# Three chunks of Y written to two Gram banks of PSUM instead of the three-bank rotation, in a fused graph-attention and convolution block

## The chip, the cores and the metric

One core of one Trainium2 chip runs the whole kernel in one launch. The metric is the device time of that launch in microseconds; lower is better. All data are fp32.

## The reference

The reference works on x of shape (32, 256, 512) with a 256x256 adjacency. Cut to what matters:

```python
h  = relu(layernorm(x))
zl, zg, v = h @ W_lang.T, h @ W_grav.T, h @ W_V.T
A_l = relu(cosine(zl, zl)) * not_eye              # 256 x 256 for each batch element
A_g = exp(-|zg_i - zg_j|^2 / (2 sigma^2)) * not_eye
K   = w_l * rows_normalised(A_l * adj) + (1 - w_l) * rows_normalised(A_g * adj)
x   = x + (K @ v) @ W_O.T
h1  = relu(layernorm(x))
x   = x + (adj * adj).T @ h1 + bias
```

## The kernel before

**Tiling.** Batch elements are taken two at a time: 16 pairs, numbered 0 to 15 here. Pair 0 is written out by itself, pairs 1 to 14 are a hardware loop of seven turns with two pairs each, and pair 15 is written out again. A pair is 512 rows of h. The products with W_lang and W_grav are folded: the kernel forms a_form = W.T W once for each of the two ("lang", kind L, and "grav", kind G), then for each pair Y = a_form h, and the Gram matrices are h Y. W_V and W_O are folded into one matrix w_vo, which PE makes in pair 0 only.

**Precision.** Operands are split into a rounded part (`_hi`) and a rest (`_lo`), and products are made of two or three passes. Each PSUM result is therefore read twice: ScalarE rounds it into `_hi` (L487), then VectorE subtracts that from the bank for `_lo` (L650). A bank is free for the next product only when the VectorE step is done.

**Y.** `project_y` (L296) makes Y of a pair in eight chunks, L0 to L3 and G0 to G3. Each chunk is one PSUM bank of 128x512: four matmuls with the high part (L308) and j + 1 with the low part (L310), so that a chunk has 5, 6, 7 or 8 matmuls. Each matmul has a weight load of its own (row PEld).

**Banks.** PSUM has eight banks here: three in rotation (`ring` 0, 1, 2), four Gram banks (`gram[b][k]`, printed as gram00, gram01, gram10 and gram11 with their numbers) and `rows`. The list `PLACES` (L50 to L55) holds the order in which results of a pair go to the rotation, 21 places; the place modulo 3 is the bank, and `bank()` (L248) makes PE wait until the result three places earlier was read. While Y is formed, gram[0][1] and gram[1][1] hold nothing that is still needed: of the four, the turned chunks of h (`turn_h_chunk`) were in gram[0][0], gram[0][1] and gram[1][0] just before, and the mixed kernels K are turned in gram[0][0] and gram[1][0] between G2 and G3 (`turn_k`).

**Order of the work on PE around the change**, in pairs 1 to 14: L0, L1, L2, L3, G0, G1, G2, `turn_k` of the pair before (eight transposes, L365), G3, `attend` (four tiles of K v, here called A0 to A3, six matmuls each, L243), the Gram products (48 matmuls), the mirror transposes, the four tiles of h w_vo, the turned h of the next pair and the convolution of the pair before. In pair 0, PE makes the four tiles of w_vo (48 matmuls, L243) after G3, where later pairs have `turn_k` and `attend`; it waits there for `c_wo_lo`, the rest of W_O, made by VectorE (h1s_lo). Pair 15 has the Gram products of its first batch element straight after A0.

**Order on VectorE** (`kernel_and_y`): lo of L0, sum of the Gaussian kernel of batch element 0 of the pair before, lo of L1, the same sum for element 1, lo of L2 and L3, `mix` twice (L753, which releases `turn_k` through `k_ready`), lo of G0, G1 and G2, the lo of the turned kernels twice (`kT_lo`, which releases A0 and A2), lo of G3. In pair 0 VectorE has instead the rest of W_V (v_lo, four chunks in one instruction), small scalar steps, the rest of W_O (h1s_lo, the same size) and then lo of G0 to G3.

Of the kernel before, what the change touches and what calls it, by code (L numbers as in the profile page):

```python
# [18 lines left out]
def adjacency_block(nc, x, adj, w_lang_t, w_grav_t, w_v, w_o_t, gate_logit, log_sigma, bias, out):  # L19
    B, N, D = x.shape  # L20
    DC = D // P
# [9 lines left out]
    with ExitStack() as ctx:  # L31
# [13 lines left out]
        gram = [[ctx.enter_context(nc.psum_tensor(f"gram{b}{k}", [P, 2, N], F32)) for k in range(NC)] for b in range(GP)]  # L45
        flat = lambda bank: bank[:].rearrange("p k n -> p (k n)")
# [3 lines left out]
        PLACES = [(name, j) for name in ("yl_lo", "yg_lo", "x1_ready", "v_lo") for j in range(4)]  # L50
# [2 lines left out]

        H_TURNED = {0: (gram[0][0], 0), 1: (gram[0][1], 0), 3: (gram[1][0], 1)}
        PLACES += [place for place in TURNS_AND_OUTPUTS if place[0] != "hT_lo" or place[1] not in H_TURNED]  # L55
        assert len(PLACES) % 3 == 0

        def place_of(name, j):
            return PLACES.index((name, j))
# [68 lines left out]
        def after(eng, name, per, p, n):  # L128
            value = per * p + n
            if isinstance(value, int) and value <= 0:  # L130
                return
            eng.wait_ge(S[name], value)
# [16 lines left out]
        def ring_bank(name, j):  # L149
            if name == "hT_lo" and j in H_TURNED:  # L150
                return flat(H_TURNED[j][0])
            return ring[place_of(name, j) % 3][:]


# [4 lines left out]
        def low_place(kind, j):  # L159
# [10 lines left out]
            ("x1_ready", 3): (flat(gram[1][0]), ("kT_lo", GP, LAST, 2)),  # L170
            ("out_ready", 0): (flat(rows), ("kl_sum", C, LAST, C)),
            ("out_ready", 1): (ring_bank("out_ready", 1), ("out_ready", C, LAST, 2)),
            ("out_ready", 2): (flat(gram[0][1]), ("x1_ready", C, LAST, 1)),
            ("out_ready", 3): (flat(gram[1][1]), ("x1_ready", C, LAST, 2)),
# [5 lines left out]
        def result_bank(name, j, q):  # L180
            return LAST_BANKS[name, j][0] if is_last(q) else ring_bank(name, j)
# [57 lines left out]
        def _(pe):  # L239
# [8 lines left out]
            def bank(reader, j, p, prior=None):  # L248
                place = place_of(reader, j)
                name, j = PLACES[(place - 3) % len(PLACES)]  # L250

                ahead = {"hT_lo": 1, "x1_ready": -1}.get(name, 0)
                if prior is not None:
                    after(pe, *prior)
                else:
                    after(pe, name, 4, p + ahead - (place < 3), j + 1)
                return ring[place % 3][:]
# [38 lines left out]
            def project_y(p, kind, js=range(DC)):  # L296
                for j in js:
                    name = f"y{KIND[kind]}_lo"
                    dst = bank(name, j, p)
                    if kind == L and j == 0:  # L300
                        after(pe, "v_lo", C, p - 1, C)
                    if kind == L and j == 2:
                        after(pe, "hT_lo", DC, p, 3)
                    a_hi, a_lo = a_form[kind]
                    for t in range(DC):
                        if kind == L and j == 0:
                            after(pe, "hT_hi", DC, p, t + 1)
                        pe.matmul(dst, a_hi[:, t, j * P:(j + 1) * P], hT[0][:, t, :], start=(t == 0), stop=False)  # L308
                    for t in range(j + 1):
                        mm = pe.matmul(dst, a_lo[:, t, j * P:(j + 1) * P], hT[0][:, t, :], start=False, stop=(t == j))  # L310
                    mm.then_inc(S[f"mm_y{KIND[kind]}"], 1)
# [78 lines left out]

            def one_pair(p, par, first=False, passes=None):
                project_y(p, L)
                if first:
                    pe.wait_ge(S["c_inexact"], 1)
                    pe.matmul(flat(rows), ones_r[:], inexact, start=True, stop=True).then_inc(S["mm_inexact"], 1)
                    pe.wait_ge(S["a_g_lo"], DC)
                    pe.wait_ge(S["a_g_twice"], DC - 1)
                    project_y(p, G)
                    pe.wait_ge(S["c_wv_lo"], 1)
                    pe.wait_ge(S["c_wo_lo"], 1)  # L400
                    for j in range(DC):
                        dst = bank("x1_ready", j, p, ("c_vo_lo", 0, 0, 1) if j == 3 else None)
                        product(dst, lambda a, t: wv_s[a][:, t, j * P:(j + 1) * P], lambda b, t: wo_s[b][:, t, :], DC, "mm_wvo")
                else:
                    project_y(p, G, (0, 1, 2))
                    turn_k(p - 1)
                    project_y(p, G, (3,))
                    attend(p)
# [76 lines left out]
        def _(act):  # L485
# [3 lines left out]
            def split_hi(p, made, place, dst, done, js=range(4)):  # L489
                for j in js:  # L490
                    after(act, made, 4, p, j + 1)
                    round_hi(dst[:, j, :], ring_bank(place, j), done)
# [573 lines left out]
```

## Time and profile before

| what | us |
|---|---|
| time, median of 3 runs | 852.13 |
| lowest and highest run | 850.67, 854.17 |
| the profiled execution, its own time | 850.71 |
| its span (first to last instruction) | 849.0 |
| PE busy | 820.5 |
| PE weight loads busy | 674.3 |
| VectorE (DVE) busy | 614.8 |
| ScalarE (ACT) busy | 390.9 |
| GpSimd (POOL) busy | 254.4 |

The profile is one execution. "Busy" is time in which an instruction of that engine ran. Weight loads (PEld) run beside matmuls, so a wait of PE is best seen as idle time in front of a weight load. In a timeline, successive instructions of one form are merged: "x4" is four of them. A merged run of a given engine begins at the time in the first column and lasts as long as the second says; what stands in square brackets is the idle time of the engine ahead of it and who ended it.

### The profile page before, as it was taken

Reading aid. Unit: us, or ns where it says so; the run is one execution under the profiler, and the core shown is the slowest. Engines: PE = TensorE matmul, PEld = TensorE weight load, DVE = VectorE, ACT = ScalarE, POOL = GpSimd, SP = SyncE. Lnnn points to the kernel's source line nnn. Section 1 sums busy time; section 2 is a strip of 40 time slices with the busy share of each in tenths; the row PEclk is TensorE's granted clock in tenths of the full one; section 3 lists DMA queues with packets and bytes.
Section 4 is the critical chain, followed back from the end, with each engine's and each line's share of the span. In section 5 each row is a group of like instructions: output and inputs, shape, how many; then the busy total and the mean of one; then the engine's idle time right before and its main releaser. Section 6 shows DMA issues by size and latency. Waiting matters only on the chain.

```text
span 849.0 us, 12589 instructions
## 1 busy us (share of the span) xinstructions
PE 820.5 (97%) x3965; PEld 674.3 (79%) x3965; DVE 614.8 (72%) x1678; ACT 390.9 (46%) x693; POOL 254.4 (30%) x293
## 2 busy tenths in 40 slices
PE   6989999999999999999999999999999999999974
PEld 5868888888888888888888888887888888788853
DVE  4544868777786877778686777868687777868467
ACT  3634545344535544453544535363454445354142
POOL 1002043341415134231513333151523414161034
PEclk9999999999999999999999999999999999999988
DMA  8010002020030202002020201102020200201002
GB/s 270 2 51 25 26 0 100 1 75 25 0 99 0 99 0 99 0 25 74 0 99 0 99 0 55 44 0 99 0 99 0 84 15 10 89 0 50 1 1 100
DMA packets 24147, 38.53 MB, mean 45 GB/s; under 512 B 2304, under 2 KB 6656, under 8 KB 24128
## 3 DMA queue, kind: packets, MB, share of 16 engines
q1 hardware_dynamic: 23984, 38.02, 13.3%
q0 software_dynamic: 144, 0.26, 0.1%
q8 instruction: 11, 0.18, 0.1%
q14 instruction: 8, 0.07, 0.0%
HBM read 21.50 MB, written 16.78 MB: 45 GB/s over the span
## 4 chain that ended last, share of the span: by engine, by line
PE 84%; DVE 10%; ACT 3%; issue 2%; DMA 1%; SPq 0%; POOL 0%; DVEq 0%; POOLq 0%
PE ring L243 37%; PE gram L243 22%; PE ring L308 9%; PE ring L310 5%; PE gram L336 3%; DVE kernels L738 3%; DVE y_lo L650 3%; PE gram L293 2%; PE gram L365 2%; PE rows L343 2%; DVE c_degc_g L742 1%; ACT y_hi L487 1%; DMA x<-in_w_grav_t 1%; PE ring L293 1%; DVE c_inv_g L744 1%
## 5 line engine op out<-in xcount | busy, mean ns | idle before, releaser
L487 ACT ACTIVATE y_hi<-ring 128x512 fp32r<-128x512 f32 x131 | 76.1, 592 | 98.2 <-PE ring L310 96.5
L650 DVE TENSOR_TENSOR y_lo<-ring,y_hi 128x512 fp32r<-128x512 f32 x131 | 87.2, 686 | 43.7 <-ACT y_hi L487 43.7
L526 ACT ACTIVATE q_sb<-gram 128x512 f32<-128x512 f32 x64 | 38.0, 594 | 159.3 <-PE gram L243 159.3
L243 PE MATMUL ring<-w_vo_hi,hT_hi 128*128 128x512 f32 x256 | 105.1, 411 | 0.0
L243 PE MATMUL ring<-w_vo_half,hT_lo 128*128 128x512 f32 x256 | 100.4, 392 | 0.0
L243 PE MATMUL ring<-w_vo_lo,hT_hi 128*128 128x512 f32 x256 | 100.3, 392 | 0.0
L243 PE MATMUL gram<-y_hi,hT_hi 128*128 128x512 f32 x256 | 99.7, 389 | 0.1
L650 DVE TENSOR_TENSOR v_lo<-ring,v_hi 128x512 fp32r<-128x512 f32 x64 | 44.2, 690 | 76.6 <-ACT v_hi L487 76.6
L243 PE MATMUL gram<-y_hi,hT_lo 128*128 128x512 f32 x256 | 99.7, 389 | 0.0
L243 PE MATMUL gram<-y_lo,hT_hi 128*128 128x512 f32 x256 | 99.6, 389 | 0.0
L776 DVE SCALAR_TENSOR_TENSOR h1s_lo<-h,h1s_hi 128x512 fp32r<-128x512 f32 x64 | 45.4, 712 | 48.9 <-POOL h L190 48.6
L967 POOL TENSOR_SCALAR c_ve<-mv 128x4 f32<-128x4 f32 (+1 forms) x17 | 4.5, 264 | 253.7 <-DVE mv L683 253.7
L983 POOL TENSOR_TENSOR x<-x,bias_b 128x512 f32<-128x512 f32 x60 | 76.0, 1296 | 9.8 <-DVE h1s_lo L776 9.8
L308 PE MATMUL ring<-hT_hi,a_grav_hi 128*128 128x512 f32 x256 | 74.2, 411 | 4.1 <-DVE y_lo L650 2.7
L999 POOL COPY x<-x_in 128x512 f32<-128x512 f32 x60 | 41.0, 697 | 111.2 <-DMA out<-x 111.2
L308 PE MATMUL ring<-hT_hi,a_lang_hi 128*128 128x512 f32 x256 | 69.1, 391 | 1.6 <-ACT a_grav_hi L487 1.6
L190 POOL TENSOR_SCALAR h<-x,c_rs,c_nm 128x512 f32<-128x512 f32 x60 | 68.0, 1145 | 1.5 <-DVE c_nm L688 1.5
L487 ACT ACTIVATE v_hi<-ring 128x512 fp32r<-128x512 f32 x64 | 37.5, 585 | 65.0 <-PE ring L243 65.0
L308 PEld LDWEIGHTS ring<-hT_hi,a_grav_hi 128*128 128x128 f32 x256 | 44.8, 188 | 22.1 <-DVE y_lo L650 14.8
L308 PEld LDWEIGHTS ring<-hT_hi,a_lang_hi 128*128 128x128 f32 x256 | 47.9, 188 | 12.3 <-issue 1.8
L243 PEld LDWEIGHTS gram<-y_hi,hT_hi 128*128 128x128 f32 x256 | 48.0, 188 | 10.5 <-issue 0.5
L243 PEld LDWEIGHTS ring<-w_vo_half,hT_lo 128*128 128x128 f32 x256 | 48.0, 188 | 10.4
(168 smaller groups left out, 1833.6 us busy)
## 6 DMA issues: line engine op xcount, KB each, us to landing
x_in<-in_x SPq DMA_DIRECT2D x64, 256.0 KB, 2.9
out<-x SPq DMA_DIRECT2D x60, 256.0 KB, 2.0
kernels<-in_w_lang_t SPq DMA_DIRECT2D x4, 256.0 KB, 4.3
x<-in_w_grav_t SPq DMA_DIRECT2D x4, 256.0 KB, 8.1
x_in<-in_w_v SPq DMA_DIRECT2D x1, 1024.0 KB, 8.0
q_sb<-in_w_o_t SPq DMA_DIRECT2D x1, 1024.0 KB, 10.2
out<-x_in SPq DMA_DIRECT2D x4, 256.0 KB, 3.2
bias_b<-in_bias POOLq DMA_DIRECT2D x1, 256.0 KB, 7.7
```

Of the source, the lines that this page charges most:

```text
L190: eng.tensor_scalar(h[:, c, :], x1_of(q)[:, c, :], rs1[:, c:c + 1], nm1[:, c:c + 1], ALU.mult, ALU.add).then_inc(S["h1_f"], 1)
L243: mm = pe.matmul(dst, lhs(a, t), rhs(b, t), start=(t == 0 and (a, b) == passes[0]), stop=(t == terms - 1 and (a, b) == passes[-1]))
L293: mm = pe.transpose(dst[:, c * P:(c + 1) * P], h[:, c, j * P:(j + 1) * P], ident[:])
L308: pe.matmul(dst, a_hi[:, t, j * P:(j + 1) * P], hT[0][:, t, :], start=(t == 0), stop=False)
L310: mm = pe.matmul(dst, a_lo[:, t, j * P:(j + 1) * P], hT[0][:, t, :], start=False, stop=(t == j))
L336: mm = pe.matmul(gram[b][k][:, kind, j * P:(j + 1) * P], q_sb[:, NC * b + j, at:at + P], ident[:], is_transpose=True, start=False, stop=Tr ...
L487: act.activation(dst, src, ACT.Copy).then_inc(S[done], 1)
L526: act.activation(q_sb[:, c, :], GRAMS[c], ACT.Copy).then_inc(S["q_copied"], 1)
L650: dve.tensor_tensor(dst, src, f(hi), ALU.subtract).then_inc(S[done], 1)
L776: dve.scalar_tensor_tensor(out=h1s[1][:, c, :], in0=h[:, c, :], scalar=0.0, in1=f(h1s[0][:, c, :]), op0=ALU.max, op1=ALU.subtract).then_in ...
L983: pool.tensor_tensor(x1[:, c, :], x1[:, c, :], bias_b[:], ALU.add).then_inc(S["x1_bias"], 1)
L999: pool.tensor_copy(x1[:, c, :], x_in[par][:, c, :]).then_inc(S["x_moved"], 1)
```

## The change

L3 and G3 go to gram[1][1] and G1 goes to gram[0][1]. The three leave the list of places, which is now 18 long. In place of the wait of the rotation they wait: L3 for the fourth read of the turned h of this pair, G1 for the second, and G3 for the lo of L3. G0 and G2 keep to the rotation but change banks and predecessors: G0 now follows L0, G2 follows L1. Behind Y, A0 follows L2 (before G1), A1 follows G0 (before G2) and A2 follows G2 (before G3); from A0 on, every result has the bank that it had.

```diff
--- before.py
+++ after.py
@@ -53,6 +53,11 @@
 
         H_TURNED = {0: (gram[0][0], 0), 1: (gram[0][1], 0), 3: (gram[1][0], 1)}
         PLACES += [place for place in TURNS_AND_OUTPUTS if place[0] != "hT_lo" or place[1] not in H_TURNED]
+
+
+        Y_SPARE = {("yl_lo", 3): (gram[1][1], ("hT_lo", DC, 0, DC)), ("yg_lo", 1): (gram[0][1], ("hT_lo", DC, 0, 2)),
+                   ("yg_lo", 3): (gram[1][1], ("yl_lo", DC, 0, DC))}
+        PLACES = [place for place in PLACES if place not in Y_SPARE]
         assert len(PLACES) % 3 == 0
 
         def place_of(name, j):
@@ -149,6 +154,8 @@
         def ring_bank(name, j):
             if name == "hT_lo" and j in H_TURNED:
                 return flat(H_TURNED[j][0])
+            if (name, j) in Y_SPARE:
+                return flat(Y_SPARE[name, j][0])
             return ring[place_of(name, j) % 3][:]
 
 
@@ -296,7 +303,12 @@
             def project_y(p, kind, js=range(DC)):
                 for j in js:
                     name = f"y{KIND[kind]}_lo"
-                    dst = bank(name, j, p)
+                    if (name, j) in Y_SPARE:
+                        dst = ring_bank(name, j)
+                        reader, per, pair, n = Y_SPARE[name, j][1]
+                        after(pe, reader, per, p + pair, n)
+                    else:
+                        dst = bank(name, j, p)
                     if kind == L and j == 0:
                         after(pe, "v_lo", C, p - 1, C)
                     if kind == L and j == 2:
```

No instruction is added, taken away or moved on any engine: only banks and waits differ. On PE, in the second half of the loop's turn, the rows of L3, G0, G1 and G2 were (ring and gram with their bank's number; `yl_lo` and `yg_lo` count the lo parts of the L and G chunks that are done, `hT_lo` the turned h that are read):

```order
L308 MATMUL ring0<-hT_hi,a_lang_hi 128x512 [waits yl_lo]
L308 MATMUL ring0<-hT_hi,a_lang_hi 128x512 x3
L310 MATMUL ring0<-hT_hi,a_lang_lo 128x512 x4
L308 MATMUL ring1<-hT_hi,a_grav_hi 128x512 [waits yl_lo]
L308 MATMUL ring1<-hT_hi,a_grav_hi 128x512 x3
L310 MATMUL ring1<-hT_hi,a_grav_lo 128x512
L308 MATMUL ring2<-hT_hi,a_grav_hi 128x512 [waits yl_lo]
L308 MATMUL ring2<-hT_hi,a_grav_hi 128x512 x3
L310 MATMUL ring2<-hT_hi,a_grav_lo 128x512 x2
L308 MATMUL ring0<-hT_hi,a_grav_hi 128x512 [waits yl_lo]
L308 MATMUL ring0<-hT_hi,a_grav_hi 128x512 x3
L310 MATMUL ring0<-hT_hi,a_grav_lo 128x512 x3
```

and now are:

```order
L320 MATMUL gram11<-hT_hi,a_lang_hi 128x512 [waits hT_lo]
L320 MATMUL gram11<-hT_hi,a_lang_hi 128x512 x3
L322 MATMUL gram11<-hT_hi,a_lang_lo 128x512 x4
L320 MATMUL ring0<-hT_hi,a_grav_hi 128x512 [waits yl_lo]
L320 MATMUL ring0<-hT_hi,a_grav_hi 128x512 x3
L322 MATMUL ring0<-hT_hi,a_grav_lo 128x512
L320 MATMUL gram01<-hT_hi,a_grav_hi 128x512 [waits hT_lo]
L320 MATMUL gram01<-hT_hi,a_grav_hi 128x512 x3
L322 MATMUL gram01<-hT_hi,a_grav_lo 128x512 x2
L320 MATMUL ring1<-hT_hi,a_grav_hi 128x512 [waits yl_lo]
L320 MATMUL ring1<-hT_hi,a_grav_hi 128x512 x3
L322 MATMUL ring1<-hT_hi,a_grav_lo 128x512 x3
```

L3 and G1 write Gram banks and wait for hT_lo; G0 has ring0 instead of ring1, G2 ring1 instead of ring0, and G2 waits for an earlier lo of an L chunk than before.

The other place is pair 0, from G1 to the first matmul of w_vo. Before:

```order
L308 MATMUL ring2<-hT_hi,a_grav_hi 128x512 [waits yl_lo]
L308 MATMUL ring2<-hT_hi,a_grav_hi 128x512 x3
L310 MATMUL ring2<-hT_hi,a_grav_lo 128x512 x2
L308 MATMUL ring0<-hT_hi,a_grav_hi 128x512 [waits yl_lo]
L308 MATMUL ring0<-hT_hi,a_grav_hi 128x512 x3
L310 MATMUL ring0<-hT_hi,a_grav_lo 128x512 x3
L308 MATMUL ring1<-hT_hi,a_grav_hi 128x512 [waits yg_lo]
L308 MATMUL ring1<-hT_hi,a_grav_hi 128x512 x3
L310 MATMUL ring1<-hT_hi,a_grav_lo 128x512 x4
L243 MATMUL ring2<-h1s_hi,v_hi 128x512 [waits yg_lo,c_wo_lo,c_wv_lo]
```

Now:

```order
L320 MATMUL gram01<-hT_hi,a_grav_hi 128x512 [waits hT_lo]
L320 MATMUL gram01<-hT_hi,a_grav_hi 128x512 x3
L322 MATMUL gram01<-hT_hi,a_grav_lo 128x512 x2
L320 MATMUL ring1<-hT_hi,a_grav_hi 128x512 [waits yl_lo]
L320 MATMUL ring1<-hT_hi,a_grav_hi 128x512 x3
L322 MATMUL ring1<-hT_hi,a_grav_lo 128x512 x3
L320 MATMUL gram11<-hT_hi,a_grav_hi 128x512 [waits yl_lo]
L320 MATMUL gram11<-hT_hi,a_grav_hi 128x512 x3
L322 MATMUL gram11<-hT_hi,a_grav_lo 128x512 x4
L250 MATMUL ring2<-h1s_hi,v_hi 128x512 [waits yl_lo,c_wo_lo,c_wv_lo]
```

G3 waited for the lo of G0 and now waits for the lo of L3; the first tile of w_vo waited for the lo of G1 and now waits for the lo of L2, beside `c_wo_lo` as before. In the loop, G3 and A0 changed their waits in the same way, and A0 keeps its waits for `kT_lo` and `v_lo`.

## Rows read from the trace of the kernel before

**Rows 1.** The page, busy time of each engine: us, share of the span, instructions.

```profile
PE 820.5 (97%) x3965; PEld 674.3 (79%) x3965; DVE 614.8 (72%) x1678; ACT 390.9 (46%) x693; POOL 254.4 (30%) x293
```

**Rows 2.** Who waited for whom, whole span: us in total, times, longest us.

```profile
PEld ring L308 <- DVE y_lo L650: 14.8, 29, 2.5
```

**Rows 3.** Timeline of the weight loads, pair 8: start, us, engine, line, what, [idle before].

```profile
435.43 0.87 PEld L308 LDWEIGHTS ring<-hT_hi,a_grav_hi 128*128 128x128 f32 x4
...
437.05 0.77 PEld L308 LDWEIGHTS ring<-hT_hi,a_grav_hi 128*128 128x128 f32 x4 [0.53 <-DVE y_lo L650]
...
438.61 0.77 PEld L308 LDWEIGHTS ring<-hT_hi,a_grav_hi 128*128 128x128 f32 x4 [0.31 <-DVE y_lo L650]
...
440.11 1.02 PEld L365 LDWEIGHTS gram<-ident,kernels 128*128 128x128 f32 x8
...
442.83 0.19 PEld L243 LDWEIGHTS ring<-v_hi,kT_hi 128*128 128x128 f32 x1
```

**Rows 4.** Timeline of the weight loads, pair 1: G0 and A0.

```profile
95.40 0.87 PEld L308 LDWEIGHTS ring<-hT_hi,a_grav_hi 128*128 128x128 f32 x4
...
102.19 0.19 PEld L243 LDWEIGHTS ring<-v_hi,kT_hi 128*128 128x128 f32 x1
```

**Rows 5.** The same view, pair 2: its one wait, at G2.

```profile
146.21 0.76 PEld L308 LDWEIGHTS ring<-hT_hi,a_grav_hi 128*128 128x128 f32 x4 [0.23 <-DVE y_lo L650]
```

**Rows 6.** Timeline of VectorE, pair 8.

```profile
428.74 0.69 DVE L667 SCALAR_TENSOR_TENSOR hT_lo<-hT_hi,gram 128x512 fp32r<-128x512 f32 x1
...
436.31 0.68 DVE L650 TENSOR_TENSOR y_lo<-ring,y_hi 128x512 fp32r<-128x512 f32 x1
...
438.47 1.66 DVE L753 SCALAR_TENSOR_TENSOR kernels<-kernels,c_fac_l 128x256 f32<-128x256 f32 x4
440.05 1.88 DVE L650 TENSOR_TENSOR y_lo<-ring,y_hi 128x512 fp32r<-128x512 f32 x3
441.85 1.28 DVE L650 TENSOR_TENSOR kT_lo<-gram,kT_hi 128x512 fp32r<-128x512 f32 x2
```

**Rows 7.** Timeline of the weight loads, pair 0.

```profile
41.93 0.19 PEld L310 LDWEIGHTS ring<-hT_hi,a_grav_lo 128*128 128x128 f32 x1
43.18 0.77 PEld L308 LDWEIGHTS ring<-hT_hi,a_grav_hi 128*128 128x128 f32 x4 [1.06 <-DVE y_lo L650]
...
48.50 0.83 PEld L308 LDWEIGHTS ring<-hT_hi,a_grav_hi 128*128 128x128 f32 x4 [2.50 <-DVE y_lo L650]
...
51.13 0.33 PEld L243 LDWEIGHTS ring<-h1s_hi,v_hi 128*128 128x128 f32 x1
...
62.71 0.19 PEld L243 LDWEIGHTS gram<-y_hi,hT_hi 128*128 128x128 f32 x1
```

**Rows 8.** Timeline of VectorE, pair 0.

```profile
42.45 1.28 DVE L650 TENSOR_TENSOR y_lo<-ring,y_hi 128x512 fp32r<-128x512 f32 x2
...
45.58 2.27 DVE L650 TENSOR_TENSOR h1s_lo<-q_sb,h1s_hi 128x2048 fp32r<-128x2048 f32 x1
47.77 1.87 DVE L650 TENSOR_TENSOR y_lo<-ring,y_hi 128x512 fp32r<-128x512 f32 x3
```

**Rows 9.** Stretches: length, busy of PE, PEld, DVE, ACT, POOL, granted PE clock, DMA.

```profile
42.00:46.00 4.00, 3.36 (x15) 2.48 (x14) 3.76 (x12) 2.69 (x3) 0.00 (x0) 1.00 0.56 167
...
48.00:50.00 2.00, 1.50 (x5) 1.23 (x6) 1.64 (x3) 0.00 (x0) 0.00 (x0) 0.78 0.01 3
50.00:52.00 2.00, 2.00 (x7) 1.52 (x6) 0.00 (x0) 0.21 (x1) 0.00 (x0) 0.50 0.03 8
...
400.00:600.00 200.00, 199.59 (x968) 164.21 (x967) 152.57 (x424) 93.89 (x166) 66.19 (x75) 1.00 0.12 42
```

**Rows 10.** The chain that ended last, pair 0: start, us, what.

```profile
63.09 10.88 PE gram L243 x48
```

**Rows 11.** Timeline, pair 15: lo of G3, then the first Gram weight load.

```profile
785.02 0.69 DVE L650 TENSOR_TENSOR y_lo<-ring,y_hi 128x512 fp32r<-128x512 f32 x1 [0.77 <-ACT y_hi L487]
...
785.79 0.19 PEld L243 LDWEIGHTS gram<-y_hi,hT_hi 128*128 128x128 f32 x1 [0.49 <-issue]
```

## The prediction

> **What bounds the kernel.** I read the busy times first: PE works for 820.5 of the span's 849.0 us, and the next engine, VectorE, for 614.8 [rows 1]. So only two things can shorten the run: fewer PE instructions, which the change does not bring, or fewer and shorter PE waits. The list of waits comes next, and its row for this change is the weight loads of Y that wait for a `y_lo` of VectorE: 14.8 us in 29 waits [rows 2]. That is the most that the change can remove, if nothing takes their place. Then I went to the timelines of single pairs to see which chunk waits, what each wait costs, and what VectorE does meanwhile. The reader should find three kinds of pair. In pairs 3 to 15 PE waits at G1 (0.53 us idle) and at G2 (0.31 to 0.33); pair 8 stands for them [rows 3]. Pair 1 waits at neither [rows 4], pair 2 only at G2, for 0.23 us [rows 5]. Pair 0 waits 1.06 us at G1 and 2.50 us at G3 [rows 7]. 26 + 1 + 2 = 29 waits.
>
> **What a wait costs.** Idle time of the weight loads is not lost time one for one. From G0 to A0 pair 8 takes 442.83 - 435.43 = 7.40 us [rows 3] and pair 1, without waits, 102.19 - 95.40 = 6.79 us [rows 4] for the same 34 chunk and turning instructions. The two waits with 0.84 us of idle time thus cost 0.61 us, each some 0.12 us less than its idle time. I use this below for every new wait.
>
> **The change, part by part.**
>
> *No instruction is added or moved*, so matmuls, evacuations and DMAs cost what they did: 0.
>
> *L3 waits for the fourth read of the turned h.* In pair 8 that read begins at 428.74 and lasts 0.69 [rows 6]; L3 comes after 18 matmuls of L0 to L2, and G0, eight matmuls behind it, starts at 435.43 [rows 3]. With 10.88 / 48 = 0.227 us per matmul [rows 10], L3 starts at 433.6, over 4 us after the read. G1's wait for the second read is older still. Cost 0. If the cover went (turned h late), the wait before L2, which asks for three of the same four reads, would be late too.
>
> *G0 and G2 follow earlier chunks, G1 leaves the rotation.* G1 waited for the lo of L2, which ends at 436.31 + 0.68 = 436.99, and began 0.06 us later at 437.05 [rows 3, 6]; G2 waited for the lo of L3, whose end is the start of the mixes, 438.47 [rows 6]. Now G2 asks for the lo of L1, which VectorE makes before that of L2, and G1 for turned h. Both waits go: 0.61 us in each of pairs 3 to 15, about 0.23 - 0.12 = 0.11 us in pair 2, none in pair 1.
>
> *What is late next in pairs 3 to 14.* Without the waits PE is at `turn_k` at 440.11 - 0.61 = 439.50 and at A0 at 442.83 - 0.61 = 442.22 [rows 3]. VectorE is not faster: its chain up to the mixes hangs on L0 and on its own sums. The four mix instructions run from 438.47 to 440.13 [rows 6], two for each batch element, so K of element 0 is there at about 439.30, in time, and K of element 1 at 440.13 + 0.06, when the fifth transpose would load at about 440.0: 0.2 us of idle time, under 0.1 us of cost. Then VectorE works without a gap through lo of G0 to G2 to `kT_lo`, begun at 441.85 [rows 6]. One such instruction of 128x512 takes 0.68, so A0 cannot load before 441.85 + 0.68 + 0.06 = 442.59. PE would be there 0.37 us earlier, and the wait costs 0.37 - 0.12 = 0.25 us (the 0.1 at `turn_k` lies inside it). So **0.61 goes and 0.25 comes back: 0.36 us per pair, 12 pairs, 4.3 us**. The trace has no such wait at A0, so both ends are kept: at best it costs nothing (0.61 per pair kept), at worst the whole 0.61 (0 kept). I take 0.36 because it is read off VectorE's own rows, which have no gap there to close.
>
> *Pair 15* has its Gram products behind A0 waiting for the lo of G3 (785.02 + 0.69 = 785.71, load at 785.79) [rows 11]. That lo itself waited 0.77 us for ScalarE, which waits for G3, so it moves up with PE: 0.5 us.
>
> *Pair 0.* G1 no longer waits: it loads at 43.18 - 1.06 = 42.12 [rows 7]. G2 needs the lo of L1, long done; G3 needs the lo of L3, and the pair of lo's begun at 42.45 is over by 43.73 [rows 8]. So G1, G2 and G3, 21 matmuls, run through in 21 x 0.227 = 4.76 us, to 46.88. The first tile of w_vo must then wait for `c_wo_lo`: the rest of W_O ends at 45.58 + 2.27 = 47.85 [rows 8]. VectorE has no gap before it, so it will not be earlier. The tile loads at 47.91, after 1.03 us idle, and the 48 matmuls of w_vo end 10.88 us later, at 58.79, where the Gram products began at 62.71 [rows 7, 10]: **3.9 us**. The lo's of G0 to G3 follow from 47.77 on and are done by about 50.3, before the tiles that need their banks. Nothing between 62.71 and the end of pair 0 waits for anything but PE's own results, so I carry the 3.9 us through.
>
> Part of that gain is clock. Behind the 2.50 us wait the granted clock was 0.78 and 0.50 of full [rows 9], that is partly and then wholly 1.2 GHz: G3's eight loads took 51.13 - 48.50 = 2.63 us instead of 1.81, and w_vo 62.71 - 51.13 = 11.58 instead of 10.88 [rows 7], together 1.52 us. Behind the 1.06 us wait the clock stayed at 1.00, 2.4 GHz [rows 9], and the new wait is 1.03 us, so I expect full clock.
>
> *A rule that speaks against more waits at bank changes.* In the loop, with two short waits in each pair, the granted clock is 1.00 over 200 us [rows 9]. The Trainium skill, TensorE: Matmul & The Clock Gate, section "A second HAM failure mode: psum-queue depth-cycling", reports a kernel that cycled through PSUM banks and whose many micro-idles made the clock swing between its two levels. By that rule the loop's waits would already cost clock, before and after; by this trace they do not. The sum by this trace is the one below; by that rule it would be rival D's.
>
> **The sum.** 3.9 (pair 0) + 0.1 (pair 2) + 4.3 (pairs 3 to 14) + 0.5 (pair 15) = 8.8 us. Against the profiled execution's own 850.71 us this gives 841.9. That execution was 1.4 us under the median of the runs, so on the median 852.13 - 8.8 = **843.3 us**. A measurement of this kernel can tell about 0.5%, 4.3 us, from no change; the bound is 847.9.
>
> **The rivals.**
>
> *A. The wait at A0 does not bite*: `kT_lo` comes earlier than I think. For it: slack at A0 was only 0.24 us by my reckoning, and a small error in it decides. Against: VectorE's rows have no gap. Gain 0.25 x 12 = 3.0 us more: 840.3.
>
> *B. VectorE takes back all of it.* Its block from the mixes to `kT_lo` has no slack, and if it ends 0.36 us later than now, A0 stands where it stood. For it: the waits of `turn_k` and of A0 both hang on that block. Against: its starts hang on L0, which does not move within a pair. Only pair 0 is left: 848.2.
>
> *C. The clock falls in pair 0 all the same*, since 1.03 us of idle time follows other idle time: 1.5 us back, 844.8.
>
> *D. Slower: the clock falls at the new wait in front of A0 in each pair.* The place is the first matmul of `attend`. The price is that of pair 0 above, 1.52 us each time, over 15 pairs 22.8 us, less 8.8: 866. It decides once a wait is long enough: 1.06 us was not, 2.50 us was, and mine is 0.37 us. All rows of the loop are against it. The Trainium skill, at the place named above, would have such swings from short waits.
>
> *E. The change does not do what it says*: bank and wait are as in the diff but the waits stay, because some other signal ends at the same moment. G1 and G2 show no other producer near 437.0, so this is unlikely: 852.
>
> **Chances.** Forecast 0.73, A 0.12, B 0.06, C 0.05, E 0.02, D 0.02. Forecast, A and C are faster by over 0.5%: 0.90. B and E lie within 0.5%: 0.08. D is slower: 0.02. The range must hold the forecast with the error of its pair-0 term and the spread of the runs (850.67 to 854.17 before), most of A, and C: 840.0 to 846.5. B, D and E are left out.
>
> **What would show it.** In the changed profile: no wait of Y's weight loads for `y_lo` (14.8 us gone); a new row of A0's weight loads waiting for `kT_lo`, near 0.37 us per pair, and small ones at `turn_k`; a period of the loop of 48.4 us where it was (442.83 - 102.19) / 7 = 48.7 [rows 3, 4]; in pair 0 one wait of about 1 us in front of w_vo with the clock at 1.00, and the Gram products begun near 58.8 instead of 62.7. A period still at 48.7 would mean B; at 48.1, A. It would be wrong altogether if L3 or G1 waited for the turned h.

## The result, and the profile after

| | before | changed |
|---|---|---|
| median of 6 runs each, us | 851.89 | 844.85 |
| lowest and highest, us | 850.67, 854.17 | 841.74, 845.95 |
| ratio of the times, 95% interval | | 0.9908 [0.9884, 0.9932] |
| the profiled execution, its own time | 850.71 | 845.26 |
| its span | 849.0 | 843.5 |

The change makes the kernel faster by 0.9%: 7.0 us by the medians, where the prediction had 8.8. Six further runs of the changed kernel (last experiment) gave 0.9931 [0.9909, 0.9952]. The sign, the place and the loop are as predicted. By the medians 1.8 of the 8.8 us are missing, in the repeat 3.0. The traces show where at least a part of them is: in the kernel's last 66 us, which the prediction did not look at.

The page of the changed kernel, busy times and the chain's shares. PE now holds 94% of the chain:

```profile
PE 816.7 (97%) x3965; PEld 675.6 (80%) x3965; DVE 614.9 (73%) x1678; ACT 390.8 (46%) x693; POOL 254.6 (30%) x293
...
PE 94%; DVE 2%; ACT 2%; DMA 1%; issue 1%; POOL 0%; SPq 0%; DVEq 0%; POOLq 0%
```

Same engines, same counts as in [rows 1]. The row of waits for `y_lo` [rows 2] is gone. In the list of waits of the changed kernel this stands in its place:

```profile
PEld ring L250 <- issue: 5.8, 15, 1.0
```

Fifteen waits: the one in pair 0 (1.04), one at A0 in each of pairs 3 to 15, and one of 0.49 near the end. They are printed as "issue", and that is a reading to be careful with: the row names no producer, yet what ends the wait can be read off VectorE. Pair 8 of the changed kernel, weight loads, from G0 to A0 (start, us, engine, line, what, [idle before]); it answers to [rows 3]:

```profile
429.92 0.87 PEld L320 LDWEIGHTS ring<-hT_hi,a_grav_hi 128*128 128x128 f32 x4
...
431.05 0.87 PEld L320 LDWEIGHTS gram<-hT_hi,a_grav_hi 128*128 128x128 f32 x4
...
432.41 0.87 PEld L320 LDWEIGHTS ring<-hT_hi,a_grav_hi 128*128 128x128 f32 x4
...
434.00 1.10 PEld L377 LDWEIGHTS gram<-ident,kernels 128*128 128x128 f32 x8
435.07 0.77 PEld L320 LDWEIGHTS gram<-hT_hi,a_grav_hi 128*128 128x128 f32 x4
...
437.09 0.19 PEld L250 LDWEIGHTS ring<-v_hi,kT_hi 128*128 128x128 f32 x1 [0.33 <-issue]
```

And VectorE in the same pair; it answers to [rows 6]:

```profile
432.96 1.66 DVE L765 SCALAR_TENSOR_TENSOR kernels<-kernels,c_fac_l 128x256 f32<-128x256 f32 x4
434.54 0.69 DVE L662 TENSOR_TENSOR y_lo<-ring,y_hi 128x512 fp32r<-128x512 f32 x1
...
436.34 1.28 DVE L662 TENSOR_TENSOR kT_lo<-gram,kT_hi 128x512 fp32r<-128x512 f32 x2
```

The first `kT_lo` ends at 436.34 + 0.68 = 437.02, and A0 loads 0.07 us later: the wait at A0 is the one that was forecast, 0.33 us idle against 0.37. From G0 to `turn_k` PE takes 434.00 - 429.92 = 4.08 us, against 440.11 - 435.43 = 4.68 [rows 3]: 0.60 goes, as forecast (0.61).

Pair 0, weight loads: the last part of G3, the first tile of w_vo, the first Gram product. It answers to [rows 7].

```profile
46.30 0.87 PEld L322 LDWEIGHTS gram<-hT_hi,a_grav_lo 128*128 128x128 f32 x4
...
48.20 0.19 PEld L250 LDWEIGHTS ring<-h1s_hi,v_hi 128*128 128x128 f32 x1 [1.04 <-issue]
...
58.98 0.19 PEld L250 LDWEIGHTS gram<-y_hi,hT_hi 128*128 128x128 f32 x1
```

The waits of 1.06 and 2.50 us are gone and one of 1.04 is there (forecast 1.03). The clock stays up, in the stretch in which it was 0.78 before [rows 9], and in the loop (length, busy PE, PEld, DVE, ACT, POOL, granted clock, DMA):

```profile
400.00:600.00 200.00, 200.00 (x978) 165.74 (x977) 151.57 (x414) 96.29 (x171) 70.25 (x77) 1.00 0.12 42
48.00:50.00 2.00, 1.76 (x8) 1.51 (x9) 2.00 (x5) 0.23 (x1) 0.00 (x0) 1.00 0.04 8
```

**Where the time is.** To compare executions piece by piece I cut each trace at four weight loads: the first of L0 in pair 0, A0 of pair 1, the first Gram load of pair 15, and the end. The start of L0 hangs on the input loads and moves by itself (34.96 before, 35.28 changed), so pieces are counted from it. "Body" is the first two, "tail" the last, which ends with the span and so is known to 0.1 us only. All in us of the profiled executions; the period is the time from A0 of pair 8 to A0 of pair 9.

| kernel | L0 to A0 of pair 1 | to Gram of pair 15 | body | tail | period |
|---|---|---|---|---|---|
| before | 67.23 | 683.60 | 750.83 | 63.21 | 48.73 |
| changed | 63.18 | 678.96 | 742.14 | 66.08 | 48.40 |
| changed, repeated | 63.21 | 678.98 | 742.19 | 65.58 | 48.41 |
| change in pair 0 alone | 63.18 | 683.62 | 746.80 | 64.90 | 48.70 |
| change in pairs 1 to 15 alone | 67.21 | 679.43 | 746.64 | 65.51 | 48.46 |
| banks moved, old waits kept | 67.23 | 684.24 | 751.47 | 65.85 | 48.74 |
| only G1 and G3 moved | 66.60 | 679.50 | 746.10 | 65.85 | 48.41 |
| changed, mix split | 63.23 | 675.77 | 739.00 | 66.01 | 48.14 |
| changed, `kT_lo` interleaved | 63.24 | 676.94 | 740.18 | 65.94 | 48.23 |
| before, tail kept busy | 65.62 | 684.21 | 749.83 | 62.86 | 48.73 |
| changed, tail kept busy | 63.21 | 679.31 | 742.52 | 62.64 | 48.40 |
| before, copies later | 67.17 | 675.77 | 742.94 | 65.46 | 48.14 |
| changed, copies later | 63.17 | 675.77 | 738.94 | 65.19 | 48.14 |
| all three together | 63.21 | 675.78 | 738.99 | 62.83 | 48.14 |

The loop's period is not the same in every pair of every profile: from A0 of pair 3 on it is 48.73 or 48.40 throughout in "before" and "changed", but 48.40 to 48.46 in three others with the new banks (experiments 2, 4 and 8), which adds 0.36 to 0.47 us from A0 of pair 2 to the end of the body.

The body became 750.83 - 742.14 = 8.69 us shorter, against 8.8 predicted. The tail became 66.08 - 63.21 = 2.87 us longer, and L0 began 0.32 later: 8.69 - 2.87 - 0.32 = 5.5, the difference of the two spans.

**The tail.** Before its last `turn_k`, in pair 15, PE waits 5.7 us for VectorE, in both kernels. In the kernel before (weight loads):

```profile
819.95 1.57 PEld L365 LDWEIGHTS gram<-ident,kernels 128*128 128x128 f32 x8 [5.70 <-DVE kernels L753]
...
824.15 0.19 PEld L243 LDWEIGHTS gram<-v_hi,kT_lo 128*128 128x128 f32 x1
...
829.88 0.19 PEld L243 LDWEIGHTS gram<-v_hi,kT_lo 128*128 128x128 f32 x1
...
842.81 0.19 PEld L243 LDWEIGHTS gram<-h1s_hi,adj_hi 128*128 128x128 f32 x1 [2.85 <-issue]
```

In the changed one:

```profile
811.61 1.57 PEld L377 LDWEIGHTS gram<-ident,kernels 128*128 128x128 f32 x8 [5.69 <-DVE kernels L765]
...
817.68 0.33 PEld L250 LDWEIGHTS gram<-v_hi,kT_hi 128*128 128x128 f32 x1
818.09 0.19 PEld L250 LDWEIGHTS gram<-v_lo,kT_hi 128*128 128x128 f32 x1
...
822.68 0.19 PEld L250 LDWEIGHTS gram<-v_hi,kT_lo 128*128 128x128 f32 x1
...
835.63 0.29 PEld L250 LDWEIGHTS gram<-h1s_hi,adj_hi 128*128 128x128 f32 x1 [3.94 <-issue]
```

The same loads take 829.88 - 819.95 = 9.93 us before and 822.68 - 811.61 = 11.07 after. Their length tells why: 0.33 us each at 1.2 GHz, 0.19 at 2.4, and the changed kernel loads at 0.19 again 6.5 us behind the wait (818.09), the one before after 4.2 (824.15). The same 1.2 GHz meets the last convolution of the changed kernel (its first load, at 835.63, takes 0.29 us) and not that of the one before (842.81, 0.19), where some 1.2 us more go; the rest, 0.5 us, lies behind the last weight load. The clock in the stretches of 8 us around the wait, before:

```profile
811.00:819.00 8.00, 3.67 (x17) 2.70 (x15) 5.87 (x28) 2.38 (x5) 0.54 (x1) 0.88 0.00 0
819.00:827.00 8.00, 6.94 (x26) 5.57 (x27) 6.14 (x13) 4.58 (x8) 2.90 (x2) 0.69 0.00 0
```

and changed:

```profile
803.00:811.00 8.00, 3.34 (x15) 2.44 (x13) 6.20 (x29) 2.24 (x5) 0.20 (x1) 1.00 0.00 0
811.00:819.00 8.00, 7.27 (x22) 5.72 (x23) 5.04 (x10) 4.39 (x8) 2.90 (x2) 0.57 0.00 0
```

In both kernels these two stretches lose the same share of the clock, 0.12 + 0.31 before and 0.43 changed. What differs is when it fell: before, already during the wait's last microseconds in the stretch up to 819.00, in the changed kernel only at its end. So in the kernel before more of the time at 1.2 GHz fell on the wait, in which PE has no work.

### The profile page after: what moved, and what is told of

Read it like the earlier page. It is cut to its first block, busy times and chain, and to the rows that moved or that the text cites. A ratio compares the mean times of both kernels' runs of the same rounds, so it can differ in the third digit from the quotient of the medians.

```text
span 843.5 us, 12589 instructions
## 1 busy us (share of the span) xinstructions
PE 816.7 (97%) x3965; PEld 675.6 (80%) x3965; DVE 614.9 (73%) x1678; ACT 390.8 (46%) x693; POOL 254.6 (30%) x293
## 4 chain that ended last, share of the span: by engine, by line
PE 94%; DVE 2%; ACT 2%; DMA 1%; issue 1%; POOL 0%; SPq 0%; DVEq 0%; POOLq 0%
PE ring L250 38%; PE gram L250 23%; PE ring L320 9%; PE gram L320 5%; PE gram L322 4%; PE ring L322 4%; PE gram L348 3%; PE gram L300 2%; PE gram L377 2%; PE rows L355 2%; DMA kernels<-in_w_lang_t 1%; PE ring L300 1%; PE ring L270 0%; ACT h L522 0%; DVE st L684 0%
## 5 line engine op out<-in xcount | busy, mean ns | idle before, releaser
L499 ACT ACTIVATE y_hi<-ring 128x512 fp32r<-128x512 f32 x83 | 49.1, 591 | 64.8 <-PE ring L322 63.6
L662 DVE TENSOR_TENSOR y_lo<-ring,y_hi 128x512 fp32r<-128x512 f32 x83 | 56.9, 686 | 15.8 <-ACT y_hi L499 15.8
L250 PEld LDWEIGHTS ring<-w_vo_half,hT_lo 128*128 128x128 f32 x256 | 48.1, 188 | 10.3
L250 PEld LDWEIGHTS gram<-y_hi,hT_hi 128*128 128x128 f32 x256 | 48.1, 188 | 10.2 <-issue 0.3
L250 PEld LDWEIGHTS gram<-y_hi,hT_lo 128*128 128x128 f32 x256 | 48.1, 188 | 10.0
L250 PEld LDWEIGHTS gram<-y_lo,hT_hi 128*128 128x128 f32 x256 | 48.1, 188 | 10.0
L250 PEld LDWEIGHTS ring<-w_vo_lo,hT_hi 128*128 128x128 f32 x256 | 48.3, 189 | 8.3
L250 PEld LDWEIGHTS ring<-w_vo_hi,hT_hi 128*128 128x128 f32 x256 | 48.3, 189 | 8.3
```

Of the source, the lines that this page charges most:

```text
L250: mm = pe.matmul(dst, lhs(a, t), rhs(b, t), start=(t == 0 and (a, b) == passes[0]), stop=(t == terms - 1 and (a, b) == passes[-1]))
L499: act.activation(dst, src, ACT.Copy).then_inc(S[done], 1)
L662: dve.tensor_tensor(dst, src, f(hi), ALU.subtract).then_inc(S[done], 1)
```

## The experiments

My theory after the result: the waits alone make the gain, the body's part is as reckoned, and what is missing is clock in the tail that has nothing to do with the banks as such. The rival: the new banks or the new order cost something of their own behind the loop. Each kernel was timed against the one before on the same chip.

**1 and 2. The change in pair 0 alone, and everywhere else.** A switch picks the old or the new list of places by pair.

```diff
+        OLD_PLACES = PLACES
+        def spared(p):
+            return isinstance(p, int) and p == 0       # 2: not (...)
...
-                    if (name, j) in Y_SPARE:
+                    if spared(p) and (name, j) in Y_SPARE:
```

> The new banks and waits in pair 0 alone; pairs 1 to 15 as before. Theory (the gain is two sums, 3.9 us in pair 0 and 0.33 to 0.36 us in each later pair, and the tail behind pair 15's Gram products varies by its clock, whatever the banks): the distance from the first L0 load to A0 of pair 1 is 4 us shorter than before, the loop's period stays at 48.73, and the time is 3.9 us under before, some 848. Rival (the clock falls at a 1 us wait in some executions): the first Gram load of pair 0 is not 4 but 2.5 us earlier. Rival (the 2.9 us that the changed profile lost in the tail are a cost of the new banks in pair 15): the tail from pair 15's first Gram load to the end is 63.2 here, as before, in every look.

> The new banks and waits in pairs 1 to 15; pair 0 as before. Theory: period 48.40, A0 of pair 15 some 4.6 us earlier than before, waits in pair 0 of 1.06 and 2.50 us with the clock at half behind the second, time 4.8 us under before on average, some 847. With the first run this adds up to the whole. Rival (pair 0's early start is what makes the loop quicker, or the other way round): the two do not add. Rival (tail cost of the new banks): the tail is 66 us here.

Pair 0 alone: 847.98 (846.17 to 849.97, 7 runs) against 851.91, ratio 0.9959 [0.994, 0.9978]; body 4.03 us shorter. The rest alone: 848.86 (846.58 to 850.31, 10 runs), 0.9965 [0.9948, 0.9982]; body 4.19 shorter. The two parts add up to 8.22 in the body, and 3.93 + 3.05 = 6.98 in the medians, which is the 7.0 of the whole change. So both halves are real, and the medians lose something that the bodies do not. The bodies' 8.22 lack 0.47 of the 8.69 of the whole change, and the gap is in the loop of the second run, whose periods are 48.40 to 48.46. In pair 0 the first run had its first Gram load 4.0 us earlier, counted from L0, so the clock did not fall at its 1 us wait; and its tail, with the old banks in pair 15, took 64.90 us and not 63.2, so a long tail needs no new bank there.

**3. Banks moved, waits kept.** The chunks have their new banks, and PE waits for the old predecessors as well.

```diff
+            def wait_as_before(reader, j, p):
+                place = OLD_PLACES.index((reader, j))
+                if reader in ("yl_lo", "yg_lo", "x1_ready") and place >= 3:
+                    name, j = OLD_PLACES[place - 3]
+                    after(pe, name, 4, p + (-1 if name == "x1_ready" else 0), j + 1)
```

> All banks as in the changed kernel, but every chunk of Y and A0 to A2 also wait for the same lo parts as before the change. Theory (only the waits matter): waits at G1 and G2 come back with 0.5 and 0.3 us of idle time, period 48.73, pair 0 has its 2.5 us wait, time as before, 852. Rival (the Gram banks themselves are quicker, by less contention between PE's writes and the two readers): part of the gain stays, 844 to 848.

851.82 (849.49 to 854.25, 10 runs), ratio 0.9994 [0.9978, 1.001]: no difference clear of the noise. Its waits for `y_lo` are nearly those of [rows 2] again, 11.1 + 4.4 = 15.5 us in 30 waits for 14.8 in 29, only under two names, since G1 and G3 now write Gram banks:

```profile
PEld gram L329 <- DVE y_lo L671: 11.1, 16, 2.5
...
PEld ring L329 <- DVE y_lo L671: 4.4, 14, 0.3
```

So a Gram bank in itself is worth nothing that these runs can show. And this kernel, with the old timing up to pair 15, had a tail of 65.85 us: the 63.21 in the profile of before does not come with the old waits in every execution.

**4. Two chunks instead of three.** Only G1 and G3 leave the rotation; L3 stays, and six places get their bank by hand.

```diff
-        Y_SPARE = {("yl_lo", 3): (gram[1][1], ("hT_lo", DC, 0, DC)), ("yg_lo", 1): (gram[0][1], ("hT_lo", DC, 0, 2)),
-                   ("yg_lo", 3): (gram[1][1], ("yl_lo", DC, 0, DC))}
+        Y_SPARE = {("yg_lo", 1): (gram[0][1], ("hT_lo", DC, 0, 2)), ("yg_lo", 3): (gram[1][1], ("hT_lo", DC, 0, DC))}
+        BY_HAND = {("yl_lo", 3): (0, ("yl_lo", 0)), ("yg_lo", 0): (1, ("yl_lo", 1)), ("yg_lo", 2): (2, ("yl_lo", 2)),
+                   ("x1_ready", 0): (2, ("yg_lo", 2)), ("x1_ready", 1): (0, ("yl_lo", 3)), ("x1_ready", 2): (1, ("yg_lo", 0))}
```

> Only G1 and G3 go to the Gram banks; L3 stays in ring 0, G0 in ring 1, G2 goes to ring 2 behind L2, A0 waits for the lo of G2, A1 for L3's. Theory (a bank's wait costs only where it ends last): in the loop A0's bank is free at 441.9 in the old profile's time, before kT_lo at 442.5, so the period is 48.40 as with three chunks. In pair 0 the first tile of w_vo waits for the lo of G2, which VectorE ends at 49.6 instead of 47.85 for c_wo_lo: 1.7 us later, after 2.8 us idle, which is more than the 2.5 us that brought the clock down, so 1.5 us more can go: pair 0 gains 0.7 to 2.2 instead of 3.9. Time 1.7 to 3.3 us over the changed kernel, 846 to 848. Rival (the third chunk is needed in the loop): period over 48.5.

848.44 (845.86 to 849.69, 10 runs), 0.9958 [0.9943, 0.9973]. The loop has nearly the whole gain (48.41; 679.50 us up to pair 15 against 678.96); pair 0 has only 0.6 of its 4.0 us. There the first tile of w_vo now follows G2 in its bank, and the lo of G2 stands behind the long W_O step on VectorE. The first tile's weight load in pair 0:

```profile
50.02 0.29 PEld L252 LDWEIGHTS ring<-h1s_hi,v_hi 128*128 128x128 f32 x1 [2.88 <-issue]
```

And the two stretches behind it:

```profile
50.00:52.00 2.00, 1.95 (x5) 1.59 (x6) 0.50 (x1) 0.00 (x0) 0.00 (x0) 0.51 0.03 8
52.00:54.00 2.00, 2.00 (x8) 1.58 (x6) 0.00 (x0) 0.00 (x0) 0.00 (x0) 0.64 0.00 0
```

The wait is 2.88 us long, and the clock falls to half. So the third chunk, L3, pays in pair 0 and next to nothing in the loop.

**5. One mix between the lo of L2 and the lo of L3** on VectorE, so that the block from the mixes to `kT_lo` begins earlier. **6. The first `kT_lo` ahead of the lo of G2.**

```diff
-                split_y(p, L, (2, 3))
+                split_y(p, L, (2,))
                 mix(q, 0)
+                split_y(p, L, (3,))
                 mix(q, 1)
```

```diff
-                split_y(p, G, (0, 1, 2))
-                kernel_lo(q)
+                split_y(p, G, (0, 1))
+                kernel_lo(q, (0,))
+                split_y(p, G, (2,))
+                kernel_lo(q, (1,))
                 split_y(p, G, (3,))
```

> The changed kernel, but on VectorE the mix of batch element 0 comes before the lo of L3 instead of behind it: it goes into the gap of 0.87 us in which VectorE waits for ScalarE. Theory (in pairs 3 to 15 what is left is VectorE's block mix, lo of G0 to G2, kT_lo): that block ends about 0.8 us earlier, the waits at turn_k and at A0 (0.33 us) go, the period falls from 48.40 to 48.14, that of PE without any wait, and the stretch from the first L0 load to pair 15's Gram loads from 742.1 to 738.8. Rival (A0 waits for its bank or for ScalarE): period stays at 48.4.

> The changed kernel, but VectorE makes kT_lo of batch element 0 before the lo of G2. Theory: A0 is released 0.6 us earlier and waits no more; the wait at turn_k (under 0.1 us of cost) stays: period 48.2, stretch to pair 15's Gram loads 739.5. Rival (A0's 0.33 us are its bank, the lo of L2, or v_lo): period stays at 48.4.

841.95 (841.04 to 842.03, 4 runs), 0.9886 [0.9862, 0.991], and 843.58 (842.84 to 844.29, 4 runs), 0.9912 [0.9888, 0.9936]. The periods fell to 48.14 and 48.23: the first is the 48.1 that the prediction gave for rival A, a loop without a wait at A0. The stretches up to pair 15's Gram loads are 739.00 (expected 738.8) and 740.18 (739.5). VectorE's idle stretch between the lo of L2 and of L3, while ScalarE still rounds L3, is filled with a mix (pair 8 of experiment 5, VectorE):

```profile
429.56 0.68 DVE L662 TENSOR_TENSOR y_lo<-ring,y_hi 128x512 fp32r<-128x512 f32 x1
430.16 0.87 DVE L765 SCALAR_TENSOR_TENSOR kernels<-kernels,c_fac_l 128x256 f32<-128x256 f32 x2
431.11 0.69 DVE L662 TENSOR_TENSOR y_lo<-gram,y_hi 128x512 fp32r<-128x512 f32 x1
...
434.42 1.28 DVE L662 TENSOR_TENSOR kT_lo<-gram,kT_hi 128x512 fp32r<-128x512 f32 x2
```

`kT_lo` of element 0 is done at 435.10, and A0 loads at 435.49 with no wait. This is the test of the term "0.25 comes back": take VectorE's lateness away, and all of the 0.6 per pair stays (48.73 - 48.14 = 0.59).

**7 and 8. The tail kept busy**, in the kernel before and in the changed one: extra matmuls into banks that are overwritten afterwards, 22 ahead of the last `turn_k`, 6 and 11 + 11 before the last convolutions. They add work and no result.

```diff
+            def keep_warm(dst, n):
+                for i in range(n):
+                    pe.matmul(dst, ones_r[:], adj2[0][:].rearrange("p k n -> p (k n)"), start=True, stop=True)
...
+                keep_warm(flat(gram[1][1]), 22)
```

> The kernel before with 50 extra matmuls behind pair 15's w_vo product, in banks that are free: 22 ahead of the last turn_k, 6 and twice 11 where PE waits in the last convolutions; their results are overwritten. Theory (the tail's 63 to 66 us depend on when the clock comes back from half after 5.7 us of idle time, and the executions' spread of 4 us with it): the granted clock stays at 1.00 in the tail, the last turn_k takes 1.0 instead of 1.6 us, the tail is about 62 in every execution, the runs' spread falls under 1 us, and the median is 849. Rival (the spread comes from elsewhere, loads at the start or the stores at the end): the spread stays at 4 us.

> The changed kernel with the same 50 matmuls in the tail. Theory: with the clock's share in the tail gone the change is worth what the stretch up to pair 15 shows, 8.7 us: 840 to 841, spread under 1 us. Rival (the change costs something in the tail itself): the distance to the run above is 6 to 7 us.

Before: 851.82 (849.65 to 854.7, 10 runs), 1.0 [0.9983, 1.0017]. Changed: 843.35 (841.5 to 846.17, 4 runs), 0.9912 [0.9878, 0.9946]. In the profiles the tails are 62.86 and 62.64, with the clock at 1.00 where it was 0.69 (stretch of the first, behind the last `turn_k`):

```profile
821.00:829.00 8.00, 7.58 (x32) 6.00 (x33) 6.23 (x12) 2.01 (x4) 3.96 (x4) 1.00 0.00 0
```

So the tail's excess is clock, and it goes with either set of banks. With both tails kept busy the medians are 851.82 - 843.35 = 8.5 us apart, near the predicted 8.8. But the interval of the second, from four runs, reaches from 4.6 to 10.4 us, which holds the rival's 6 to 7 as well, and the two profiled bodies are only 749.83 - 742.52 = 7.3 apart, mainly as the clock did not fall in pair 0 of the first (below). My expectations failed in both: the kernel before did not fall to 849, the changed one was at 843.35 and not at 840 to 841, and the runs spread over 5.1 and 4.7 us instead of under 1. The tail is not all that differs between executions. Nor is the clock all of it: the four runs of the changed kernel spread from 841.50 to 846.17 with a granted clock of 0.999 to 1.000 over the whole execution. In the kernel before clock has a share: of its ten runs the four at 0.996 are the slowest (852.24 to 854.70), and the three fastest (849.65 to 850.29) are at 0.999 to 1.000. One more place that differs showed in this very profile. The wait of 2.50 us at G3 of pair 0 is there as ever (weight loads, then the stretch behind):

```profile
48.83 0.76 PEld L308 LDWEIGHTS ring<-hT_hi,a_grav_hi 128*128 128x128 f32 x4 [2.50 <-DVE y_lo L660]
...
50.56 0.19 PEld L243 LDWEIGHTS ring<-h1s_hi,v_hi 128*128 128x128 f32 x1
```

```profile
50.00:52.00 2.00, 2.00 (x11) 1.64 (x10) 0.38 (x1) 0.60 (x1) 0.00 (x0) 1.00 0.03 8
```

but the clock did not fall behind it, and G3 and w_vo took what they take at full clock (L0 to the first Gram load 26.14 us, 27.75 in the profile of before).

**9 and 10. GpSimd's copies of x held back**, in the kernel before and in the changed one. I had asked why G1 and G2 wait at all from pair 3 on, and not in pair 1. In the kernel before, pair 8, VectorE forms the two sums of the Gaussian kernel while GpSimd copies x. The two sums and the first small step behind them:

```profile
432.33 0.42 DVE L738 CUSTOM_DVE_ANT_0 kernels<-kernels,mask 128x256 f32<-128x256 f32 x1
...
432.68 0.83 DVE L738 CUSTOM_DVE_ANT_0 kernels<-kernels,mask 128x256 f32<-128x256 f32 x1
...
433.54 0.46 DVE L742 TENSOR_SCALAR c_degc_g<-c_sum_g 128x2 f32<-128x2 f32 x1
```

And GpSimd at that time:

```profile
432.37 1.60 POOL L999 COPY x<-x_in 128x512 f32<-128x512 f32 x2 [0.58 <-DMA out<-x]
```

The first sum takes 0.42 us, the second, beside GpSimd's copy, 0.83, and the step that otherwise takes 0.17 takes 0.46. The pairs agree: both are long in each of pairs 3 to 15, the 13 pairs in which PE waits at G1 and at G2; in pair 1 neither is, and in pair 2 one sum takes 0.56. The Trainium skill, SBUF — State Buffer, section "Who interferes with whom", says that a VectorE instruction with two inputs in SBUF contends with a GpSimd instruction that reads SBUF; this trace agrees, with 0.41 us on the sum. The edit makes the copies wait until the mixes are done:

```diff
+                        after(pool, "k_ready", GP, q, GP)
```

> The kernel before, but GpSimd's four copies of x for pair p + 1's residual (move_x) also wait for k_ready, so that they run behind VectorE's sums of the Gaussian kernel and not beside them. Theory (pairs 3 to 15 wait at G1 and G2 and pair 1 does not, because there a VectorE sum instruction that starts in a GpSimd copy takes 0.83 us instead of 0.42): lo of L1, L2 and L3 come 0.7 us earlier, both waits go with the old banks too, period 48.14, some 7 us under before, as much as the bank change gives in the loop and more, so the change is worth nothing in the loop if the copies are out of the way. Rival (the copies have nothing to do with it; the chain is late by its own work): period 48.73.

> The changed kernel with the same later copies. Theory: VectorE's block is 0.7 us earlier, the 0.33 us wait at A0 and the one at turn_k go, period 48.14. The executions' spread, 4 us before and changed but 1 us where the mix was moved up, comes from where the copies fall on VectorE's sums, which depends on when the stores of the pair before land: it falls to 1 to 2 us. Rival (the spread comes from the tail's clock): spread stays at 4 us.

Before with later copies: 845.5 (842.86 to 846.75, 6 runs), 0.992 [0.9898, 0.9942]. Changed with later copies: 841.71 (840.82 to 842.93, 5 runs), 0.9884 [0.9863, 0.9906]. Pair 8 of the first, VectorE's second sum and the step behind:

```profile
429.87 0.42 DVE L738 CUSTOM_DVE_ANT_0 kernels<-kernels,mask 128x256 f32<-128x256 f32 x1
...
430.33 0.17 DVE L742 TENSOR_SCALAR c_degc_g<-c_sum_g 128x2 f32<-128x2 f32 x1
```

Its row of waits:

```profile
PEld ring L308 <- DVE y_lo L650: 3.6, 2, 2.5
```

Second sum and step are back at 0.42 and 0.17, and of the 29 waits the two of pair 0 are left (1.06 + 2.50). With the old banks the period is 48.14, shorter than the changed kernel's. So the loop's waits had two cures: another bank, or a VectorE that is 0.7 us less late. The second is the better one, as it also brings `kT_lo` in time. With it, the bank change is worth nothing in the loop (48.14 and 48.14) and 4.0 us in pair 0: 742.94 - 738.94 in the bodies, 845.5 - 841.71 = 3.8 in the medians. On the spread my expectation is not borne out: with later copies it was 2.1 us in the changed kernel (expected 1 to 2), but 3.9 in the kernel before.

**11. Together:** the changed banks, the split mix, the later copies and the tail kept busy.

> The changed kernel with the mix moved up, the copies later and the tail kept busy by 50 extra matmuls. Theory: loop at 48.14, that is PE without a wait, tail 62.7, no clock lost: 836 to 838, under both kernels; spread 1 to 2 us. Rival (the tail's clock was not worth anything in the median, as the two runs of it say): 841, as with the mix alone.

839.33 (838.72 to 842.02, 5 runs), 0.9863 [0.9839, 0.9886]: the lowest median of all, 1.4% under the kernel before, and 846.23 - 839.33 = 6.9 us under the changed kernel on the same chip (experiment 12). It lies between the 836 to 838 expected and the rival's 841, and the spread is 3.3 us, not 1 to 2. The period is 48.14 here too, so split mix and later copies cure the same wait; one of them is enough.

**12. The changed kernel again**, to see whether its long tail was chance.

> The changed kernel once more, for the ratio over more executions and for a second trace: distance from the first L0 load to pair 15's Gram loads 742.1 and a tail of 63 to 66 us if the tail carries the spread; other distances in the loop if the loop carries it.

846.23 (843.76 to 847.35, 6 runs), 0.9931 [0.9909, 0.9952]. Body 742.19, the same within 0.05; tail 65.58, long again; L0 began at 36.43, 1.5 us later than in the profile of before.

## Why the prediction was right, and what it missed

- **Cost of L3's new wait, 0:** right, no idle time at L3 or G1 in any pair.
- **Pair 0, 3.9 us:** 4.05 in the profile, 4.03 alone. The new wait was 1.04 for 1.03, and the clock stayed at 1.00, so rival C fell. The term contained 1.52 us of clock that the profile of before showed. Experiment 7 had the same wait without that fall, so in such executions the term is 2.4 us. That was not in the range's reasoning, and could not be seen in one profile. The clock fell behind this wait in the profiles of before and of experiments 2, 3 and 9, and not in that of experiment 7.
- **Pair 2, 0.1:** A0 of pair 1 to A0 of pair 2 fell from 48.25 to 48.13.
- **Pairs 3 to 14, 4.3, and pair 15, 0.5:** from A0 of pair 2 to the Gram products of pair 15 the trace became 4.5 us shorter, for 4.8. Up to A0 of pair 14 it is 3.9 of the 4.3, behind it 0.6 for 0.5. Per pair 0.33 (48.73 to 48.40), for 0.36. In pair 8, 0.60 goes and 0.37 comes back up to A0, of which 0.1 is made up behind it: 0.27 in all, for 0.25 reckoned. Experiments 5 and 6 divide it: 48.40 - 48.23 = 0.17 us go with the wait at A0 alone, and the other 48.23 - 48.14 = 0.09 are the stop at the fifth transpose (under 0.1 reckoned, inside the 0.25), where `turn_k`'s loads took 1.10 us for 1.02.
- **Rivals A and B** differed from the forecast only in when `kT_lo` comes. Experiments 5 and 6 moved just that, and the periods 48.14 and 48.23 show that it decides. **D** fell: 200 us of the loop at 1.00 with a wait of 0.33 in each pair. **E** fell, and experiment 3 shows that the change does nothing as long as the old waits stay.
- **The sum, 843.3 us:** 844.85, inside the range. The step that was off is one that the prediction passed over: it took the time behind the Gram products of pair 15 as unchanged, by the profile of before. That profile's tail, 63.21 us, is the shortest of all profiles without extra matmuls; the ten others have 64.90 to 66.08, also where pair 15 has the old banks (experiments 1 and 9: 64.90 and 65.46) or the old waits (experiment 3: 65.85). The row that could have warned was there: a clock of 0.88 and 0.69 around the end of a wait of 5.70 us, in a stretch that PE does not fill.

**What stays open.** Why the medians moved by 7.0 and 5.8 us where the bodies moved by 8.7. A part may be clock that more executions lose than the profiled ones. Beside the kernel before, three have its waits in pair 0 and an untouched tail. Experiment 3, with the old timing, had a mean granted clock of 0.9902 over its ten runs, as the kernel before had over 28 on the same chip. Experiments 2 and 9, with the shorter loops, had 0.9875 and 0.9872 (the kernel before: 0.9902 and 0.9909 on their chips). From 0.9902 to 0.9875 are 2.3 us of full clock in 849 us, by my estimate the most that it can have cost. Why the kernels with the shorter loop should be at 1.2 GHz for longer is not shown. And clock is not all, as the kernel before gained nothing in the median from a busy tail.

Four things were seen to differ between executions: the fall of the clock in pair 0 (1.6 us), the tail (up to 2.9 us), the start of L0 (34.85 to 36.43), and pair 2 with the old banks. There four profiles have 48.25, 48.46, 48.88 and 48.87 us from A0 of pair 1 to A0 of pair 2, and in each of them one sum or the small step behind the sums is long in pair 2 (0.56 for 0.42, or 0.58 for 0.17); with the copies held back (experiment 9) the distance is 48.13, so this comes with the copies too. Whether the four add up to the spread is not settled.

## What to carry to other kernels

When a wait for a bank goes, look at once at the next thing PE asks of the same late engine, and reckon it from that engine's own rows; here this gave the period to 0.03 us. Then ask why that engine is late: its slow instructions stood beside a copy of another engine, and moving the copy was worth more in the loop than the banks. Read the clock of the first and last microseconds too, in more than one execution, before a profile is taken as the base of a sum: a gap of some us there makes a term of 3 us that no instruction accounts for.

## What was unexpected of the hardware

- The same wait of 2.50 us, at the same place of the same program up to there, brought the granted clock to 0.78 and 0.50 in one execution and left it at 1.00 in another (experiment 7). Behind 2.88 us it fell to 0.51; behind 1.04 and 1.06 it did not fall.
- Behind the same 5.7 us wait the clock was back at 2.4 GHz after 4.2 us in one execution and after 6.5 in another, at the same matmuls: 1.1 us. In the first it had fallen earlier in the wait.
- Two instructions of VectorE went from 0.42 to 0.83 and from 0.17 to 0.46 us beside a copy on GpSimd, and those 0.7 us made each of 13 pairs 0.59 us longer through waits of PE (48.73 against 48.14).
